# Gate and up products of the feed-forward layers in pairs of hidden slices, with their half-height products side by side on both row halves of TensorE

### What is the reference?

```python
scores = sigmoid(x @ gate_weight.T)                        # x: 16384 x 192, normalised
topk_score, topk_ids = top_k(scores.T, 2048)               # 2,048 tokens for each of 16 experts
xg = x[topk_ids]
gate = silu(einsum('ecd,efd->ecf', xg, Wg))                # f = 768
up = einsum('ecd,efd->ecf', xg, Wu)
out = einsum('ecf,edf->ecd', gate * up, Wd) * topk_score[..., None]
y = zeros((n, d)).at[topk_ids.reshape(-1)].add(out)
shared = silu(x @ Ws_g.T) * (x @ Ws_u.T) @ Ws_d.T          # f = 384
h = h + y + shared
```

### What does the change do?

The hidden slices are taken in pairs. For each of the four products of a pair (gate and up of two slices) four full-height chunks are accumulated first, each as two matmuls of 256 tokens into two different PSUM banks (one bank holds 256 tokens of gate and 256 of up). Then come the low-weight products of inputs 128 to 191, which now use 64 rows only: eight matmuls of 64 rows x 256 tokens, those of the first 256 tokens on rows 0 to 63 and those of the second on rows 64 to 127, taken in turn. The low x low product is gone. For that, x chunk 1 of the second 256 tokens stands the other way round (low part on partitions 0 to 63, high part on 64 to 127), so the packed row in DRAM holds the high part of inputs 128 to 191 twice: 896 bytes instead of 768, written with one more GpSimd copy for each sequence in the attention stage; the row that an expert gathers grows from 832 to 960 bytes.

The rest follows from it: gate and up take four PSUM banks in two turns, h moves from PSUM to SBUF, h_hi and h_lo have four slots instead of three, the down products of two slices come together, the transposed chunks of a block are turned and copied in two halves, and the helper work of VectorE (id lists, weight splits, the search) is placed anew. The shared stage runs 48 pairs across its blocks; since a block has three slices there, the down products of its stages go 3, 2, 1, 3, 2, 1, ... slices.

```diff
+HALF_BLOCK = BLOCK // 2
+WHOLE = tuple(x for x in CHUNKS if x != (3, 1))
...
+        self.silu = m.sb("silu", [P, 2, 2, HALF_BLOCK], F32)
+        self.h = m.sb("h", [P, 2, 2, HALF_BLOCK], F32)
+        self.h_hi = m.sb("h_hi", [P, 4, BLOCK], F16)
+        self.h_lo = m.sb("h_lo", [P, 4, BLOCK], F16)
...
-        self.g_ps, self.u_ps, self.h_ps = m.bank("g_ps"), m.bank("u_ps"), m.bank("h_ps")
+        self.gu_ps = [m.ps(f"gu_ps{i}", [P, 2, 2, HALF_BLOCK], F32) for i in range(2)]
...
-        need(pe, self.silu_done, b.times(nf, f))
-        for ps, w, done in ((self.g_ps, wg, self.g_mm), (self.u_ps, wu, self.u_mm)):
-            if ps is self.u_ps:
-                need(pe, self.h_done, b.times(nf, f))
-            for c, (s, x) in enumerate(CHUNKS):
-                last = pe.matmul(ps[:], w[:, s, f * P:(f + 1) * P], chunks[:, x, :],
-                                 start=c == 0, stop=c == len(CHUNKS) - 1)
-            last.then_inc(done, 1)
...
+    def gate_up(self, pe, u, w, chunks):
+        halves = [(slice(REST * i, REST * i + REST), slice(HALF_BLOCK * i, HALF_BLOCK * (i + 1))) for i in (0, 1)]
+        for v in (0, 1):
+            cols = slice(w[v][2] * P, (w[v][2] + 1) * P)
+            need(pe, self.h_done, u + v - 1)
+            for j in (0, 1):
+                for c, (s, x) in enumerate(WHOLE):
+                    for half, (rows, tokens) in enumerate(halves):
+                        pe.matmul(self.gu_ps[v][:, half, j, :], w[v][j][:, s, cols], chunks[v][:, x, tokens],
+                                  start=j == 0 and c == 0, stop=False, skip_group_check=True)
+        for v in (0, 1):
+            cols = slice(w[v][2] * P, (w[v][2] + 1) * P)
+            for j in (0, 1):
+                first, second = [pe.matmul(self.gu_ps[v][:, half, j, :], w[v][j][rows, 3, cols], chunks[v][rows, 1, tokens],
+                                           start=False, stop=True, skip_group_check=True)
+                                 for half, (rows, tokens) in enumerate(halves)]
+        first.then_inc(self.pair_mm, 1)
+        second.then_inc(self.pair_mm, 1)
...
+    def gated(self, act, u):
+        act.wait_ge(self.pair_mm, 2 * (u // 2 + 1))
+        need(act, self.h_done, u - 1)
+        self.nc.scalar.activation(self.silu[:, u % 2], self.gu_ps[u % 2][:, :, 0, :], ACT.Silu,
+                                  scale=1.0 / SPLIT).then_inc(self.silu_done, 1)
...
+    def hidden(self, dve, u):
+        dve.wait_ge(self.pair_mm, 2 * (u // 2 + 1))
+        dve.wait_ge(self.silu_done, u + 1)
+        need(dve, self.lo_done, u - 1)
+        self.nc.vector.scalar_tensor_tensor(out=self.h[:, u % 2], in0=self.gu_ps[u % 2][:, :, 1, :], scalar=1.0 / SPLIT,
+                                            in1=self.silu[:, u % 2], op0=ALU.mult, op1=ALU.mult).then_inc(self.h_done, 1)
...
+def chunk_columns(t, c):
+    start = (0, P if t < TILES // 2 else D, 2 * P + REST)[c]
+    return slice(start, start + P)
...
+    downs, todo = [], list(range(UNITS))
+    while todo:
+        ready = []
+        while todo and todo[0] < 2 * len(downs) and not (ready and todo[0] % nf == 0):
+            ready.append(todo.pop(0))
+        downs.append(ready)
...
-    places = {1: ("rows", 0), 3: ("rows", 1), 5: ("rows", 2), 7: ("rows", 3), 9: ("ids", 0)}
+    places = {0: ("rows", 0), 1: ("rows", 1), 2: ("rows", 2), 3: ("rows", 3), 4: ("ids", 0)}
...
+                for j in range(nf // 2):
+                    u = b.times(nf, 2 * j)
+                    if b.live(n):
+                        w = wgu[:, parity]
+                        ff.gate_up(pe, u, [(w[:, 0], w[:, 1], f) for f in (2 * j, 2 * j + 1)], [ff.chunks[:, b.slot(2)]] * 2)
+                    at(2 * j)
+                    if j:
+                        if j == 1 and i.live(n):
+                            pe.wait_ge(got[i.slot(2)], i.use(2, 16 * TILES, 16 * TILES))
+                        ff.turn(pe, i, n, j - 1, lambda t, s: rows[:, t.slot(2), s, 0:ROWS // 2].bitcast(F16), k["eye16"])
+                    if j and b.live(n):
+                        ff.down(pe, u - 2, wd[:, parity])
+                        ff.down(pe, u - 1, wd[:, parity])
```

More of the change, by code:

```diff
@@ L34 @@
 PACK = 3 * P
+ROWS = PACK + REST
 SPLIT = 64.0
@@ L542, in attention @@
         work = m.sb("work", [P, STEPS, D], F32)
-        xpack = m.sb("xpack", [P, 2, STEPS, PACK], F16)
+        xpack = m.sb("xpack", [P, 2, STEPS, ROWS], F16)
         d_ps = [m.bank(f"d_ps{i}") for i in range(3)]
@@ L613, in norm @@
                 nc.gpsimd.tensor_tensor(xpack[:, a, :, D:2 * P], work[:, :, P:D], xpack[:, a, :, P:D], ALU.subtract)
-                nc.gpsimd.tensor_tensor(xpack[:, a, :, 2 * P:PACK], work[:, :, 0:P], xpack[:, a, :, 0:P],
+                nc.gpsimd.tensor_copy(xpack[:, a, :, 2 * P:2 * P + REST], xpack[:, a, :, P:D])
+                nc.gpsimd.tensor_tensor(xpack[:, a, :, 2 * P + REST:ROWS], work[:, :, 0:P], xpack[:, a, :, 0:P],
                                         ALU.subtract).then_inc(xlo_done, 1)
@@ L673, in step @@
                     sp.wait_ge(xlo_done, t.times(1, 1))
-                    rows = pack_dram[SEQ * t.c:SEQ * t.c + SEQ, 0:PACK // 2].rearrange("(s p) d -> p s d", p=P)
+                    rows = pack_dram[SEQ * t.c:SEQ * t.c + SEQ, 0:ROWS // 2].rearrange("(s p) d -> p s d", p=P)
                     sp.dma_start(rows, xpack[:, a].bitcast(U32)).then_inc(pack_out[a], 16)
@@ L936, in __init__, with turn @@
          self.lo_done, self.down_mm) = (m.sem(x) for x in (
-             "turned", "chunks_done", "g_mm", "u_mm", "silu_done", "h_done", "hi_done", "lo_done", "down_mm"))
+             "turned", "chunks_done", "pair_mm", "silu_done", "h_done", "hi_done", "lo_done", "down_mm"))
     def y_tile(self, t):
         return self.y_ps[:, t // 2, t % 2 * D:(t % 2 + 1) * D]
-    def turn(self, pe, b, n, rows, eye):
+    def turn(self, pe, b, n, half, rows, eye):
         if b.live(n):
-            need(pe, self.chunks_done, b.times(1, 0))
-            for t in range(TILES):
+            need(pe, self.chunks_done, b.times(2, half))
+            for t in range(2 * half, 2 * half + 2):
@@ L948, in turn @@
                 for c in range(3):
-                    last = pe.transpose(self.c_ps[:, c, t * P:(t + 1) * P], rows(b, t)[:, c * P:(c + 1) * P], eye[:])
+                    last = pe.transpose(self.c_ps[:, c, t % 2 * P:(t % 2 + 1) * P], rows(b, t)[:, chunk_columns(t, c)], eye[:])
             last.then_inc(self.turned, 1)
[L952 to L956, removed]
-        need(pe, self.silu_done, b.times(nf, f))
-        for ps, w, done in ((self.g_ps, wg, self.g_mm), (self.u_ps, wu, self.u_mm)):
-            if ps is self.u_ps:
-                need(pe, self.h_done, b.times(nf, f))
-            for c, (s, x) in enumerate(CHUNKS):
-                last = pe.matmul(ps[:], w[:, s, f * P:(f + 1) * P], chunks[:, x, :],
-                                 start=c == 0, stop=c == len(CHUNKS) - 1)
-            last.then_inc(done, 1)
@@ L971, in down @@
+    def down(self, pe, u, wd):
+        b, f = divmod(u, self.nf)
+        pe.wait_ge(self.lo_done, u + 1)
         if f == 0:
-            need(pe, self.y_done, b.times(1, 0))
+            need(pe, self.y_done, b)
         for t in range(TILES):
@@ L976, in down @@
             for c, (h, part) in enumerate(((self.h_hi, 0), (self.h_hi, 1), (self.h_lo, 0))):
-                last = pe.matmul(self.y_tile(t), h[:, f % 3, cols], wd[:, f, part, :],
+                last = pe.matmul(self.y_tile(t), h[:, u % 4, cols], wd[:, f, part, :],
                                  start=f == 0 and c == 0 and t % 2 == 0, stop=f == self.nf - 1 and c == 2,
@@ L980, in down, with keep_chunks @@
         last.then_inc(self.down_mm, 1)
-    def keep_chunks(self, act, b, n):
+    def keep_chunks(self, act, b, n, half):
         if b.live(n):
[L985 to L998, removed]
@@ L1001, in hidden @@
[L1001 to L1009, removed]
@@ L1011, in rest @@
[L1011 to L1017, removed]
+            act.wait_ge(self.turned, b.times(2, half + 1))
+            need(act, self.pair_mm, b.times(self.nf, -self.nf))
@@ new lines, in keep_chunks, with high @@
+            self.nc.scalar.copy(self.chunks[:, b.slot(2), :, half * HALF_BLOCK:(half + 1) * HALF_BLOCK],
+                                self.c_ps).then_inc(self.chunks_done, 1)
+    def gated(self, act, u):
[3 more added lines that the diff above has]
+                                  scale=1.0 / SPLIT).then_inc(self.silu_done, 1)
+    def high(self, act, u):
+        act.wait_ge(self.h_done, u + 1)
+        need(act, self.down_mm, u - 3)
+        self.nc.scalar.copy(self.h_hi[:, u % 4], self.h[:, u % 2].rearrange("p a n -> p (a n)")).then_inc(self.hi_done, 1)
@@ new lines, in hidden, with rest @@
+    def hidden(self, dve, u):
[4 more added lines that the diff above has]
+                                            in1=self.silu[:, u % 2], op0=ALU.mult, op1=ALU.mult).then_inc(self.h_done, 1)
+    def rest(self, dve, u):
```

(130 more changed lines are left out.)

15 lines of the change are left out of this document (6 added, 9 removed).

### Where does the old version spend its time?

One profiled execution on the slowest core, in us unless ns is written; L12 is line 12 of the kernel. 1 busy time (PEld: TensorE's weight loads), 2 busy tenths in 40 slices (PEclk: granted clock), 3 DMA queues, 4 the chain that ended last, 5 costly groups with the idle time before them and its releaser, 6 DMA issues. The chain is left out here.

```text
span 2783.0 us, 61058 instructions
## 1 busy us (share of the span) xinstructions
PE 2527.3 (91%) x23384; PEld 1637.3 (59%) x23384; DVE 1991.4 (72%) x4430; ACT 1558.6 (56%) x2043; POOL 1324.5 (48%) x1557
## 2 busy tenths in 40 slices
PE   5898688888888858999948999999999999999997
PEld 3555266666666547666625666666666666666664
DVE  6888699999999735888845666666666665666653
ACT  5787488998999913333323444444444444444443
POOL 6787146666666750000004454554545454554453
PEclk9999699999999979999968999999999999999998
DMA  5666566766666335222233333333334343343222
GB/s 146 196 205 198 119 143 158 155 161 161 155 155 164 106 98 171 83 84 83 84 86 74 73 73 75 70 56 59 74 72 73 74 73 63 51 76 69 41 43 23
DMA packets 245186, 286.62 MB, mean 103 GB/s; under 512 B 45344, under 2 KB 217760, under 8 KB 244896
## 3 DMA queue, kind: packets, MB, share of 16 engines
q1 hardware_dynamic: 189600, 217.67, 29.3%
q0 software_dynamic: 55296, 65.05, 14.5%
HBM read 179.32 MB, written 103.28 MB: 102 GB/s over the span
## 5 line engine op out<-in xcount | busy, mean ns | idle before, releaser
L1557 POOL DMA_INDIRECT out<-experts_y,experts_ids x256 | 403.9, 1578 | 410.7 <-DVE experts_y L1656 352.1
L998 ACT CAST experts_h_hi<-experts_h_ps 128x512 f16<-128x512 f32 x384 | 225.1, 586 | 509.9 <-DVE experts_h_ps L1008 509.9
L962 PE MATMUL experts_g_ps<-experts_chunks,experts_wgu 128*128 128x512 f16 x1920 | 478.1, 380 | 1.6 <-ACT experts_chunks L987 1.6
L962 PE MATMUL experts_u_ps<-experts_chunks,experts_wgu 128*128 128x512 f16 x1920 | 478.3, 380 | 0.0
L1008 DVE SCALAR_TENSOR_TENSOR experts_h_ps<-experts_u_ps,experts_silu 128x512 f32<-128x512 f32 x384 | 268.1, 698 | 268.4 <-PE experts_u_ps L962 251.7
L977 PE MATMUL experts_y_ps<-experts_wd,experts_h_hi 128*128 128x192 f16 x3072 | 411.9, 246 | 2.6 <-DVE experts_h_lo L1016 1.2
L1016 DVE TENSOR_TENSOR experts_h_lo<-experts_h_ps,experts_h_hi 128x512 f16<-128x512 f32 x384 | 265.0, 690 | 205.0 <-ACT experts_h_hi L998 205.0
L811 DVE TENSOR_SCALAR att_dist<-att_d_ps 128x512 f32<-128x512 f32 x576 | 376.7, 679 | 27.1 <-PE att_d_ps L704 15.2
L977 PE MATMUL experts_y_ps<-experts_wd,experts_h_lo 128*128 128x192 f16 x1536 | 377.9, 246 | 0.0
L1544 POOL DMA_INDIRECT experts_rows<-packs,experts_ids x256 | 250.0, 976 | 265.7 <-DVE experts_ids L1640 112.8
L977 PEld LDWEIGHTS experts_y_ps<-experts_wd,experts_h_hi 128*128 128x128 f16 x3072 | 276.5, 98 | 107.1 <-DVE experts_h_lo L1016 38.4
(11 more groups left out here) (211 smaller groups left out, 4752.4 us busy)
## 6 DMA issues: line engine op xcount, KB each, us to landing
att_moving<-stack SPq DMA_DIRECT2D x128, 192.0 KB
att_fixed<-stack SPq DMA_DIRECT2D x256, 96.0 KB
values<-emb_vals SPq DMA_DIRECT2D x64, 204.0 KB
att_vals<-values SPq DMA_DIRECT2D x64, 204.0 KB
h<-emb_h SPq DMA_DIRECT2D x64, 192.0 KB
att_hb<-h SPq DMA_DIRECT2D x64, 192.0 KB, 2.5
h<-att_h SPq DMA_DIRECT2D x64, 192.0 KB, 2.7
packs<-att_xpack SPq DMA_DIRECT2D x64, 192.0 KB, 3.0
```

Of the source, the lines that this page charges most:

```text
L962: last = pe.matmul(ps[:], w[:, s, f * P:(f + 1) * P], chunks[:, x, :], start=c == 0, stop=c == len(CHUNKS) - 1)
L998: self.nc.scalar.copy(self.h_hi[:, f % 3], self.h_ps[:]).then_inc(self.hi_done, 1)
L1557: nc.gpsimd.indirect_dma_start(out=out_dram, in_=y[:, a, s, :], in_offset=None, compute_op=ALU.add, out_offset=bass.IndirectOffsetOnAxis(a ...
```

### How long did it take before?

| what | before |
|---|---|
| time, median of 3 | 2781.57 us |
| the profiled execution's own time, and its span | 2784.72 us, 2783.0 us |
| TensorE matmul busy | 2527.3 us (91%) |
| TensorE weight loads busy (beside the matmuls) | 1637.3 us (59%) |
| VectorE busy | 1991.4 us (72%) |
| ScalarE busy | 1558.6 us (56%) |
| GpSimd busy | 1324.5 us (48%) |
| granted TensorE clock, mean | 0.966 of full speed |
| chain that ended last: TensorE, VectorE, ScalarE | 42%, 4%, 1% of the span |
| experts' gate and up matmuls (L962), 128x512 | 1,920 each, 478.1 and 478.3 us busy |
| experts' down matmuls (L977), 128x192 | 3,072 and 1,536, 411.9 and 377.9 us busy |

### What was expected?

The prediction took TensorE as the bound in the shared stage and the experts. Its terms summed as 2782 - 104 + 17 = 2695 us; it forecast 2693 us, range 2673 to 2728.

### What happened to the run time?

Run time went down by 1.2%.

The changed kernel takes 2748.03 us (median of 4 runs, 2747.11 to 2748.44) against 2781.57 us before: a ratio of 0.9878, 95% interval 0.9862 to 0.9894. That is 33.5 us faster, clear of noise, and a third of the 104 us of matmul time that the prediction took away. The profiled execution has a span of 2746.7 us against 2783.0 us.

A forecast was written before the change was run, and what follows sets the result against it.

The forecast's parts named there:

- the 104 us of matmul time: Gate and up matmuls, experts and shared stage: 0.216 us saved a slice, 384 and 96 slices, 104 us.
- the 0.43 us to be saved: Gate and up matmuls: the predicted gain for each pair of slices, 0.43 us.
- TensorE is the bound, so matmul time saved is time saved: Shared stage and experts: TensorE busy 100.00 of 100 and 199.82 of 200 us, if the new order leaves no gaps.
- The halves run together, a couple of 256 columns costs 0.108 us: Gate and up: two side-by-side couples of 256 columns, 0.108 us each, replace two of a slice's ten matmuls.
- 0.216 us saved a slice, 104 us in all: Gate and up: two of ten matmuls give way to two couples, over 384 expert and 96 shared slices.
- Cutting to 256 columns costs nothing: The other gate and up matmuls: no cost, since transposes of 128 columns and down products' 192 stream without gaps.
- Given back: 10 us in the shared stage, since one down product doesn't cover the 1.6 us to the first h: Shared stage, every third stage with a single down product: 0.6 us x 16 lost, some 10 us.
- VectorE's bunched id and search work, priced at 5 us: VectorE's bunched id and search work: may cost 5 us more.
- A longer ramp, wider gathers, GpSimd's copy: 2 us: A longer ramp, wider gathers and GpSimd's added copy: may cost 2 us.
- proof of side-by-side work: Attention stage: matmuls on a quarter of the columns last 391 ns but take 80 ns busy each; row halves assumed alike.

### Why was the prediction wrong?

The forecast was 2693 us (range 2673 to 2728) with a chance of 0.88 for faster; the kernel was faster, but at 2748.03 us the gain was 33.5 us and not 89, and the time is outside the range. Its own terms add up to 2695 us, 2 more than it forecast, which changes nothing here.

The main cause is the switch between full-height and half-height matmuls. The low-weight products of inputs 128 to 191 run in pairs on TensorE's two row halves as hoped, but each time the engine goes from 128-row tiles to 64-row tiles or back, 96 ns pass in which no matmul starts: 205 ns from the last full-height start to the first half-height one, where the pitch (the distance from start to start) is 109. The step after each change is 10 ns longer as well. That is two switches a pair of slices, 2 x 106 ns = 0.21 us of the 0.43 us to be saved, and 0.21 x 240 pairs = 51 us over the kernel. With the same matmuls placed so that the form changes four times a pair instead of twice, the kernel took 2798.35 us, 50 us more. Take 51 us from the measured 2748 and 2697 us is left, inside the range.

Point by point:

- *TensorE is the bound, so matmul time saved is time saved.* Right. It was busy 200.00 of 200 us in the experts after the change too, and 97.98 of 100 in the shared stage.
- *The halves run together, a couple of 256 columns costs 0.108 us.* Right within 1 ns. The two of a couple start 3 to 4 ns apart and couples follow at 109; with each couple run twice the kernel took 2852.66 us, which is 0.109 us for every added couple. The Trainium skill (TensorE: Matmul & The Clock Gate, Part 3, The mechanism) says that matmuls on different row groups start about 4 ns apart, and the trace agrees.
- *0.216 us saved a slice, 104 us in all.* This is the step that failed. It counted columns and left out what lies between two forms. The term should have been 104 - 51 (switches) - 11 (next point) = 42 us, as the 0.175 us that a pair saves from start to start gives too. The gross 104 is real: with the eight half-height matmuls at full height the changed kernel took 2804.38 us, 56 us more, and those 56 are the gain net of the 51 for the switches.
- *Cutting to 256 columns costs nothing.* Wrong, by a small size. The pitch is 109.2 ns and not 107.9, 1.3 ns x 36 steps (32 full-height matmuls and four couples) x 240 pairs = 11 us. The kernel before with nothing changed but this cut took 2791.77 us against 2781.96, 10 us slower. The prediction argued from matmuls of 128 and 192 columns that these "stream without gaps"; no gap is seen at 256 either, the pitch alone is longer.
- *Given back: 10 us in the shared stage, since one down product doesn't cover the 1.6 us to the first h.* Right, in kind and in size, but it was not all. The two longest rows of TensorE's waits from 1090 to 1420 us, and one of the waits in the timeline, after:

```profile
PE shared_gu_ps L971 <- DVE shared_h L1023: 7.6, 16, 1.5
PE shared_y_ps L992 <- DVE shared_out L1260: 3.4, 1, 3.4
```

```profile
1210.92 0.25 PE L992 MATMUL shared_y_ps<-kept_sd,shared_h_lo 128*128 128x192 f16 x1
...
1211.57 1.70 PE L971 MATMUL shared_gu_ps<-network_chunks,kept_others 128*128 128x256 f16 x14 [0.40 <-DVE shared_h L1023]
```

  Sixteen waits: the first behind the first pair, which has no down products yet, the others once in three stages. The 7.6 us count only what lies behind the recorded end of a matmul, which comes after the next could have started. From start to start one of the fifteen takes 0.65 us instead of 0.08, so they cost 0.57 us each, 8.5 in all, and the first costs 1.6: together 10 us, as predicted. The second row was not foreseen: at the end the last block's down products wait until VectorE has taken the block before out of the same PSUM banks. That costs 3.6 us from start to start, and right behind this idle time the granted clock is 0.50 from 1411.7 to 1415.1 us (the 1.2 GHz level), where down matmuls follow at 160 ns instead of 83, another 1.7 us. The kernel before waited 1.4 us near its end for h's low part, so the tail is 4 us worse. With these the shared stage ended 3.3 us slower than before, although its 48 pairs save 8 us, and although the kernel before ran the first ten matmuls of this stage at the 0.50 clock, at 427 ns instead of 216, which cost it 2 us that the changed kernel didn't pay. VectorE's bunched id and search work, priced at 5 us, caused no wait that the profile shows there or in the steady experts.
- *A longer ramp, wider gathers, GpSimd's copy: 2 us.* 3.0 us are lost before the shared stage and 1.1 between it and the experts, twice the term; but two profiled executions whose code up to there is the same differ by 2.9 us at that point, so how much the change causes is open.
- Not foreseen, to the good: in the kernel before, h's low part often came too late for the first weight load of the down products. Of the 383 handovers from the up product to the down products in the experts from 1490 us on, 47 took about 307 ns and 15 about 470 ns instead of 216, and 14 from the gate to the up product, whose bank VectorE had not yet read, took about 382: together with the 10 ns longer step behind the late ones 11 us. After the change, with the down products a pair behind, these waits are gone from the load queue. The experts gained 43.7 us: 34 from 192 pairs at 0.175 us and 11 from here make 45, 1 too many.

Adding it up: 42 (240 pairs) - 10 (waits for h) - 4 (the tail) + 2 (the clock at the start of the shared stage) + 11 (the late handovers) - 3.0 - 1.1 = 37 us, beside 36.3 us between the two profiled spans.

Could it have been read before? Yes, the kernel before already changes form, in its embedding stage, from 128 x 128 tiles to 128 x 64 ones for the last 64 query features and back. Timeline of before, weight loads of that stage:

```profile
150.87 0.32 PEld L452 LDWEIGHTS emb_q_ps<-emb_chunks,first_wqkv 128*128 128x128 f16 x3
...
151.39 0.47 PEld L452 LDWEIGHTS emb_q_ps<-emb_chunks,first_wqkv 128*64 128x64 f16 x5 [0.21 <-issue]
...
152.06 0.28 PEld L458 LDWEIGHTS emb_v_ps<-first_wqkv,emb_chunks 128*128 128x128 f16 x4 [0.20 <-ACT emb_vals L396]
```

The same 0.21 us of idle load queue stands at the change into the narrow form (the 0.20 us at the change back is put down to ScalarE), and starts taken one by one give 109 ns at 256 columns within a form, 202 into the narrow one and 205 out of it each time. The prediction took its proof of side-by-side work from the attention's column quarters, and that stage has the price of entering them too. From the waits of the load queue of before, 500 to 900 us, the rows at L728 (into the 128 x 32 tiles) and L699 (back to 128 x 128):

```profile
PEld att_o_ps L728 <- issue: 21.1, 116, 0.2
...
PEld att_d_ps L699 <- issue: 15.5, 78, 0.2
```

There the first quarter matmul starts 202 to 203 ns after a full-width one, and the full-width one 205 ns after the last quarter. The mean of 80 ns of busy time for each quarter matmul doesn't show this; the distances between starts do.

What stays open is what the engine does in the 96 ns. It is close to the recorded length of one weight load (92 to 98 ns), and the load no longer starts a matmul ahead, so an exposed load (one that no running matmul hides) would explain it; so would waiting until the array is empty. A late load in the kernel before speaks against the first:

```profile
1567.64 0.69 DVE L1016 TENSOR_TENSOR experts_h_lo<-experts_h_ps,experts_h_hi 128x512 f16<-128x512 f32 x1 [0.65 <-ACT experts_h_hi L998]
1567.92 0.38 PE L962 MATMUL experts_u_ps<-experts_chunks,experts_wgu 128*128 128x512 f16 x1
...
1568.39 0.11 PEld L977 LDWEIGHTS experts_y_ps<-experts_wd,experts_h_hi 128*128 128x128 f16 x2 [0.58 <-DVE experts_h_lo L1016]
1568.39 0.34 PE L977 MATMUL experts_y_ps<-experts_wd,experts_h_hi 128*128 128x192 f16 x2
```

VectorE's record of h_lo ends 57 ns before the first down matmul starts, and the load lies between the two, with no form changed. If that record ends when the load is released, an exposed load and the handover together take no more than 57 ns, less than the 96. The Trainium skill (the same page and section) says that a weight load overlaps matmuls in flight only when its row groups differ from theirs, or into the background weight buffer. A load for rows 0 to 63 behind a full-height matmul has no free row group, which fits; full-height loads do run ahead of their matmuls here, which fits the buffer. Why a load of another form doesn't use that buffer no run here shows. Nor was a kernel tried that changes form less often than once a pair.

### What carries over to other kernels?

Side-by-side matmuls on row halves pay by the couple and cost by the visit: 0.109 us gained for each couple of 256 columns (it replaces two such matmuls in sequence), 0.21 us lost for going in and out. Four couples a visit left 0.23 us (56 us over 240 visits); by these numbers, an estimate, two would break even and one would lose. So gather as many as the PSUM banks can hold open before changing form. Before pricing a new tile form, look in the trace for any place where the kernel already changes form, and read the distance between the last start of one and the first of the other, and the load queue's idle time there.

And when slices are paired across blocks of an odd number, look at the stage that comes out short: the shared stage lost by stalls and its tail more than the 8 us that its matmuls had gained.

### What did the runs show of the hardware?

- A change of tile form costs TensorE about 96 ns at the full clock: 205 ns from start to start instead of 109 from 128 x 128 to 64 x 128 tiles, 202 instead of 106 back from them, 202 and 205 instead of 109 between 128 x 128 and 128 x 64 ones. The next step is 10 ns longer too after a change between the first two. Doubling the changes, by 480 in the kernel, cost 50 us. The profile puts it down to "issue", and the page's PE busy share hides it, since a recorded matmul (272 ns) is longer than the gap.
- Within the half-height form two weight loads start 3 ns apart and so do two matmuls; eight matmuls of 64 x 256 take 0.55 us to the next start and sixteen 0.98 us, so beyond the switch the rate is that of half as many full-height ones.
- float16 matmuls of 256 columns with a load each follow at 109.2 ns, those of 512 at 215.8: 1.2% more for the same columns.
- The recorded duration of a matmul hides part of a wait: waits of TensorE that the profile gives as 0.40 us cost 0.57 us from start to start.
